# Attention pair: reciprocals stored in 16-byte pieces, value units summed in PSUM, x loaded one slot earlier

## What was changed

The reciprocals lie in DRAM as (partition, tile) and not as (tile, partition), so the store writes 16 contiguous bytes for each partition; the row that comes back is in the order (query, tile), and VectorE reads it with a stride of four when it scales the product. A value unit is now six products of 128 columns, all three terms of a block adding up in the same 128 columns of PSUM. ScalarE takes the high half from there straight to v_hi (it waits for the last value product that reads v_hi), VectorE subtracts it from PSUM to make v_lo, one slot later, and TensorE's next unit waits for that subtraction. The tile stage and the three GpSimd operations are gone. The load of x, its high and low halves and the copy xr each move to an earlier slot.

```diff
@@ -37,12 +37,10 @@
 
 UNITS = {0: "gn1", 1: "gn2", 2: "v2", 3: "v3", 4: "k0", 5: "k1", 6: "q0", 7: "w0", 8: "q1", 9: "tp0", 10: "w1",
          11: "tp1", 12: "w2", 13: "w3", 14: "v0", 15: "v1"}
-STAGES = 4
-STAGE = {name: n % STAGES for n, name in enumerate(UNITS[s] for s in range(SLOTS) if UNITS[s][0] in "vw")}
-X_SLOT = 7
-X_LO_SLOTS = (8, 10)
-XR_SLOT = 3
-XS_SLOT = 4
+X_SLOT = 6
+X_LO_SLOTS = (7, 9)
+XR_SLOT = 1
+XS_SLOT = 2
 H_SLOT = 2
 H_LO_SLOTS = (3, 4)
 RES_SLOTS = (5, 9)
@@ -199,14 +197,13 @@
         k_hi, k_lo = sb("k_hi", [C, N], F32R), sb("k_lo", [C, N], F32R)
         v_hi = [sb(f"v_hi{n}", [P, KB, C], F32R) for n in range(2)]
         v_lo = [sb(f"v_lo{n}", [P, KB, C], F32R) for n in range(2)]
-        stage = sb("stage", [P, STAGES, 2, 2, C])
         e = sb("e", [P, N])
         pair = sb("pair", [P, PAIRS, 2, N], F16)
         pair_t = sb("pair_t", [P, PAIRS, 2 * KB, P], F16)
         et = [sb(f"et{n}", [P, 2, KB, HALF], F32R) for n in range(2)]
         neg_max, den, rden = sb("neg_max", [P, 4]), sb("den", [P, 2, GROUP]), sb("rden", [P, 2, GROUP])
         rden_row = sb("rden_row", [P, 2, HALF])
-        rden_dram = nc.dram_tensor("rden_dram", (2, GROUP, P), F32).ap()
+        rden_dram = nc.dram_tensor("rden_dram", (2, P, GROUP), F32).ap()
 
         stats, mean_var, gmv = sb("stats", [C, 2, 6]), sb("mean_var", [C, 2]), sb("gmv", [C, 2])
         dev, dev2, gvar, gvar_eps, rstd = (sb(n, [C, 1]) for n in ("dev", "dev2", "gvar", "gvar_eps", "rstd"))
@@ -250,8 +247,6 @@
         s_theta = sem("theta_hi_ready")
         s_direct = sem("unit_hi_lo_ready")
         s_phi = sem("phi_twice")
-        s_sum = sem("values_summed")
-        s_split_hi = sem("values_hi")
         s_split = sem("values_split")
         s_xhi = sem("x_hi_ready")
         s_xsplit = sem("x_split")
@@ -306,8 +301,7 @@
 
                 sp.wait_ge(s_rden_row[g], 16 * before(same_group(first), it, first))
                 sp.sem_inc(s_carrier)
-                sp.dma_start(rden_dram[g].rearrange("t q -> q t"), rden[:, g, :],
-                             allow_slow_non_contiguous=True).then_inc(s_rden_dram[g], 16)
+                sp.dma_start(rden_dram[g], rden[:, g, :]).then_inc(s_rden_dram[g], 16)
 
             def reciprocals_in(it, s):
                 first = s - 6
@@ -319,7 +313,7 @@
                 sp.wait_ge(s_taken, or_none(n - 1))
                 sp.sem_inc(s_carrier)
                 sp.dma_start(rden_row[:, g, :],
-                             rden_dram[g].rearrange("t q -> (t q)").partition_broadcast(P)).then_inc(s_rden_row[g], 16)
+                             rden_dram[g].rearrange("q t -> (q t)").partition_broadcast(P)).then_inc(s_rden_row[g], 16)
 
             def image_loads(it, s):
                 i = it.i
@@ -439,6 +433,7 @@
 
                 pe.wait_ge(s_evac, before(unit_at, it, s))
                 pe.wait_ge(s_direct, before(direct_at, it, s))
+                pe.wait_ge(s_split, before(values_at, it, s))
                 if name == "gn1":
                     pe.wait_ge(s_mv, before(gn1_at, it, s) + 1)
                     mm = pe.matmul(m_ps[:, 0:2], group_avg[:, :], mean_var[:, :], start=True, stop=True)
@@ -457,10 +452,8 @@
                     if name[0] in "vw":
                         for b in range(2):
                             px = slice((2 * part + b) * P, (2 * part + b + 1) * P)
-                            pe.matmul(m_ps[:, 2 * b * C:2 * (b + 1) * C], hi[:, px],
-                                      w[:, :, :].rearrange("p a c -> p (a c)"), start=True, stop=False)
-                            mm = pe.matmul(m_ps[:, 2 * b * C:(2 * b + 1) * C], lo[:, px], w[:, 0, :],
-                                           start=False, stop=True)
+                            mm = product(m_ps[:, b * C:(b + 1) * C], [(hi[:, px], w[:, 0, :]), (lo[:, px], w[:, 0, :]),
+                                                                      (hi[:, px], w[:, 1, :])])
                     else:
                         px = slice(half * HALF, (half + 1) * HALF)
                         mm = product(m_ps[:, :], [(w[:, 0, :], hi[:, px]), (w[:, 0, :], lo[:, px]),
@@ -517,9 +510,10 @@
                     nc.scalar.activation(phi2[D:C, 0, cols], m_ps[D:C, :], ACT.Identity,
                                          bias=vec_ready[D:C, 0:1]).then_inc(s_evac, 1)
                 elif name[0] in "vw":
-                    act.wait_ge(s_split, or_none(before(values_at, it, s) + 1 - STAGES))
-                    nc.scalar.activation(stage[:, STAGE[name], :, :, :],
-                                         m_ps[:, :].rearrange("p (b t c) -> p b t c", b=2, t=2),
+
+                    act.wait_ge(s_pv, or_none(before(group_at, it, 0 if name[0] == "w" else PHASE if s > PHASE else -PHASE)))
+                    nc.scalar.activation(v_hi[int(name[0] == "w")][:, 2 * half:2 * half + 2, :],
+                                         m_ps[:, 0:2 * C].rearrange("p (b c) -> p b c", b=2),
                                          ACT.Copy).then_inc(s_evac, 1)
                 else:
                     act.wait_ge(s_scores, before(tile_at, it, 0))
@@ -677,7 +671,9 @@
                     m = before(lambda g: out1_at(g) and (g - OUT_LAG) // GROUP % 2 == half, it, s)
                     dve.wait_ge(s_store[half], 16 * m)
                 to = x1 if here(out0_at, it, s) else y_sb
-                nc.vector.tensor_tensor(to[:, cols], o_ps[:, :], rden_row[:, g, :], ALU.mult).then_inc(s_taken, 1)
+                nc.vector.tensor_tensor(to[:, cols].rearrange("c (t q) -> c t q", t=GROUP),
+                                        o_ps[:, :].rearrange("c (t q) -> c t q", t=GROUP),
+                                        rden_row[:, g, :].rearrange("c (q t) -> c t q", t=GROUP), ALU.mult).then_inc(s_taken, 1)
 
             def outputs(it, s, half):
                 cols = slice(half * HALF, (half + 1) * HALF)
@@ -702,9 +698,14 @@
 
             def unit_lo(it, s):
                 s = s - 1
+                name = UNITS[s % SLOTS]
+                if here(values_at, it, s):
+                    hi, lo = (v[int(name[0] == "w")][:, 2 * int(name[-1]):2 * int(name[-1]) + 2, :] for v in (v_hi, v_lo))
+                    dve.wait_ge(s_evac, before(unit_at, it, s) + 1)
+                    nc.vector.tensor_tensor(lo, m_ps[:, 0:2 * C].rearrange("p (b c) -> p b c", b=2), hi.bitcast(F32),
+                                            ALU.subtract).then_inc(s_split, 1)
                 if not here(direct_at, it, s):
                     return
-                name = UNITS[s % SLOTS]
                 cols = slice(int(name[-1]) * HALF, (int(name[-1]) + 1) * HALF)
                 if name[0] == "t":
                     dve.wait_ge(s_theta, before(tp_at, it, s) + 1)
@@ -809,24 +810,6 @@
                     pool.wait_ge(s_xhi, before(x_at, it, s))
                     rest(x_lo[:, cols], xs[:, cols], x_hi[:, cols], s_xsplit)
 
-            def split_values(it, s):
-                if not here(values_at, it, s - 1):
-                    return
-                name = UNITS[(s - 1) % SLOTS]
-                n = before(values_at, it, s - 1)
-                total, part = (stage[:, STAGE[name], :, t, :] for t in range(2))
-                pool.wait_ge(s_evac, before(unit_at, it, s - 1) + 1)
-                nc.gpsimd.tensor_tensor(total, total, part, ALU.add).then_inc(s_sum, 1)
-
-                pool.wait_ge(s_pv, or_none(before(group_at, it, 0) if name[0] == "w"
-                                           else before(group_at, it, PHASE if s > PHASE else -PHASE)))
-                layer = int(name[0] == "w")
-                hi, lo = (v[layer][:, 2 * int(name[-1]):2 * int(name[-1]) + 2, :] for v in (v_hi, v_lo))
-                pool.wait_ge(s_sum, n + 1)
-                scaled(hi, total, 1.0, 1.0, ALU.mult, ALU.mult).then_inc(s_split_hi, 1)
-                pool.wait_ge(s_split_hi, n + 1)
-                rest(lo, total, hi, s_split)
-
             def outputs(it, s):
                 first = s - OUT_LAG
                 half = first // GROUP % 2
@@ -841,7 +824,6 @@
                 for s in range(SLOTS):
                     casts(it, s)
                     inputs_lo(it, s)
-                    split_values(it, s)
                     outputs(it, s)
                     group_norm(it, s)
 
```

## What the kernel has to compute

```python
# block 0: theta, phi: 64 channels, values are x itself
f = softmax(einsum('ndq,ndk->nqk', theta(x), phi(x)) * 64 ** -0.5)
x1 = x + conv1x1(einsum('nqk,nck->ncq', f, x), W_fuse, b_fuse)
# block 1: group norm, then q, k, v: 128 channels
h = group_norm(x1, 32 groups)
a = softmax(einsum('bic,bcj->bij', q(h), k(h)) * 128 ** -0.5)
y = x1 + conv1x1(einsum('bcj,bij->bci', v(h), a), p_w, p_b)
```

## Where the time went without the edit

| what | before |
|---|---|
| median of three runs | 2479.89 us (2476.52 to 2480.52) |
| profiled execution's own time | 2480.26 us |
| its span | 2478.5 us |
| granted TensorE clock, mean | 0.904 |
| busy: TensorE (PE) / VectorE (DVE) / ScalarE (ACT) / GpSimd (POOL) | 1926.6 / 1587.0 / 1570.7 / 1538.9 us |
| DMA packets | 909238, of them 871457 under 512 bytes |
| DMA transposes pair_t<-pair | 384, median 4.7 us to landing |
| PE waiting for x_lo from POOL (line 771) | 106.2 us |
| value unit on ACT: stage<-m_ps, 128x512 | 256 times, 596 ns |
| value unit on POOL: sum / v_hi / v_lo, 128x256 | 256 times, 738 / 405 / 759 ns |
| DVE remainder of a q unit from PSUM, 128x512 | 64 times, 742 ns |

### Its profile

The page is one execution under the profiler, slowest core; times in us unless marked ns, Lnnn a source line. Parts: engine busy times, 40 slices in busy tenths (PEclk is TensorE's granted clock), DMA queues, the critical chain, the costliest instruction groups (busy, mean ns, idle before and its releaser), DMA issues.

```text
span 2478.5 us, 33388 instructions
## 1 busy us (share of the span) xinstructions
PE 1926.6 (78%) x8388; PEld 1525.2 (62%) x8388; DVE 1587.0 (64%) x1706; ACT 1570.7 (63%) x2281; POOL 1538.9 (62%) x1605
## 2 busy tenths in 40 slices
PE   5778778787878777787777787877787777877876
PEld 4656666566666666666666565666666666666654
DVE  4656666666676666666666665766666666756653
ACT  4656667666666666566666666666666666766643
POOL 3566656667566666557665666665666665665654
PEclk8888899899899899898998998998988899988988
DMA  5699999999999999999999999999999999999994
GB/s 89 88 123 124 108 116 130 117 112 121 124 116 114 128 118 105 124 120 116 111 123 121 116 117 128 115 114 125 120 108 122 126 107 125 128 110 111 122 99 81
DMA packets 909238, 286.32 MB, mean 116 GB/s; under 512 B 871457, under 2 KB 872353, under 8 KB 909217
## 3 DMA queue, kind: packets, MB, share of 16 engines
q1 hardware_dynamic: 909216, 286.08, 97.5%
HBM read 50.86 MB, written 17.04 MB: 27 GB/s over the span
## 4 chain that ended last, share of the span: by engine, by line
DMA 50%; SPq 36%; issue 8%; PE 3%; ACT 1%; POOL 1%; DVE 1%; POOLq 0%; DVEq 0%; ACTq 0%
DMA rden_dram<-rden 47%; SPq L296 28%; DMA pair_t<-pair 2%; SPq L351 2%; SPq L321 2%; SPq L341 1%; PE s_ps L372 1%; SPq L331 1%; PE o_ps L372 1%; DMA xs<-in_x 1%; PE s_ps L408 0%; PE m_ps L372 0%; POOL et L755 0%; ACT et L576 0%; ACT s_ps L565 0%
## 5 line engine op out<-in xcount | busy, mean ns | idle before, releaser
L755 POOL TENSOR_SCALAR et<-pair_t 128x2048 fp32r<-128x2048 f16 x384 | 733.3, 1910 | 756.4 <-DMA pair_t<-pair 752.9
L372 PE MATMUL o_ps<-et,v_hi 128*128 128x512 f32 x2048 | 821.7, 444 | 183.2 <-POOL v_lo L771 154.5
L631 DVE TENSOR_REDUCE neg_max<-s_ps 128x1 f32<-128x1024 f32 x512 | 623.1, 1217 | 430.8 <-PE s_ps L372 419.2
L372 PEld LDWEIGHTS o_ps<-et,v_hi 128*128 128x128 f32 x2048 | 425.8, 208 | 279.1 <-POOL v_lo L771 145.9
L648 DVE SCALAR_TENSOR_TENSOR pair<-s_ps,pair 128x1024 f16<-128x1024 f32 x384 | 467.7, 1218 | 48.0 <-ACT pair L588 46.8
L588 ACT ACTIVATE pair<-s_ps 128x1024 f16<-128x1024 f32 x384 | 392.9, 1023 | 102.1 <-DMA pair_t<-pair 84.1
L372 PE MATMUL o_ps<-et,v_lo 128*128 128x512 f32 x1024 | 437.5, 427 | 0.0
L565 ACT ACTIVATE s_ps<-s_ps,neg_max 128x1024 f32<-128x1024 f32 x384 | 416.7, 1085 | 19.9 <-DVE neg_max L631 13.8
L372 PE MATMUL s_ps<-phi,theta 128*128 128x512 f32 x1024 | 324.8, 446 | 8.1 <-DMA phi<-phi 4.8
L642 DVE SCALAR_TENSOR_TENSOR et<-s_ps,et 128x1024 fp32r<-128x1024 f32 x128 | 156.8, 1225 | 223.3 <-ACT et L576 220.4
L372 PEld LDWEIGHTS s_ps<-phi,theta 128*128 128x128 f32 x1024 | 228.0, 224 | 65.1 <-issue 5.3
(11 more groups left out here) (89 smaller groups left out, 2477.3 us busy)
## 6 DMA issues: line engine op xcount, KB each, us to landing
rden_row<-rden_dram SPq DMA_DIRECT2D x128, 256.0 KB, 5.0
xs<-in_x SPq DMA_DIRECT2D x32, 512.0 KB, 4.3
phi<-phi SPq DMA_DIRECT2D x64, 256.0 KB, 4.6
out_y<-y_sb SPq DMA_DIRECT2D x64, 256.0 KB, 2.5
pair_t<-pair SPq DMA_TRANSPOSE x384, 4.7
rden_dram<-rden SPq DMA_DIRECT2D x128, 2.0 KB, 10.1
w_f<-in_w_fuse_t SPq DMA_DIRECT2D x1, 64.0 KB, 2.7
ident_sb<-in_ident SPq DMA_DIRECT2D x1, 64.0 KB, 2.2
```

Source lines behind the costliest of these rows:

```text
L372: mm = pe.matmul(out, lhs_t, rhs, start=start and n == 0, stop=stop and n == len(terms) - 1)
L631: nc.vector.tensor_reduce(neg_max[:, t % 4:t % 4 + 1], s_ps[:, part(t), :], AX.X, ALU.max, negate=True).then_inc(s_max, 1)
L755: return nc.gpsimd.tensor_scalar(*args)
```

## Timing with the edit

New time over old: 0.8848, so faster.

The changed kernel took 2192.61 us (median of four runs, 2191.47 to 2196.24) against 2478.77 us before in the same set: a ratio of 0.8848, 95% interval 0.8833 to 0.8864, or 286 us less. It became faster, as forecast, but it took 193 us more than the 2000 us forecast and lies outside the range.

The account below looks back on a forecast made before the run. The SyncE queue's store wait set the pace; removing 840 to 970 us leaves its chain 1500 to 1640, so TensorE bounds: 1926.6 us at 92 to 95% gives 2030 to 2095, clock possibly returning some. Predicted 2000 us, range 1890 to 2120.

Parts of the forecast that it names:

- The main cause: SyncE queue: waiting for the reciprocal store's landing sets the pace; 16-byte pieces take 840 to 970 us from this chain.
- The forecast of 2.5 to 3.5 us for the landing: Reciprocal store as 128 pieces of 16 bytes: lands in 2.5 us, up to 3.5 behind transposes, instead of 10.1.
- The next limit: TensorE, once the store wait is gone: busy time 1926.6 us at 92 to 95% gives 2030 to 2095 us.
- two stretches of 9 us during a store: TensorE with a store in flight and other engines' work ready: busy 8.51 of 9.00 and 8.75 of 9.50 us.
- slack of VectorE: Stretches behind the stores: TensorE idle over a third of the time, VectorE (DVE) with slack in all of them.
- VectorE's sum: VectorE gains 256 subtractions of some 0.4 us, 100 us, and would be 85% busy in 2000 us.
- The value units' price on TensorE: Value units on TensorE: keep their 768 columns and gain two weight loads each, with no visible cost.
- GpSimd: The three passes for sum, high and low part leave GpSimd, about 487 us off the path.
- The early x: Earlier load of x: removes part of TensorE's waits for x_lo, 106 us in all.
- The other side: Value-subtraction waits behind VectorE's maxima add over 5 us per period, giving about 2600 us; called unlikely, slower at 0.02.

## Afterwards

### Why the time fell, but to 2193 us and not to 2000

**The main cause, right.** The prediction held that the landing of the reciprocal store, waited for in the order of the SyncE queue, set the pace, and that 16-byte pieces take the wait away. With this layout alone in the kernel before, it took 2163.6 us on a chip on which the kernel before took 2333.3 (2478.8 in the first measurement); with everything else changed but not this, 2355.4. From the kernel before to the changed one the queue's wait for the store fell from 866.8 to 3.5 us, and its landing from 10.1 to 1.4 us. The load on the DMA engines fell too, but the transposes landed hardly sooner (4.4 us after 4.7), which speaks for the wait and not the load. The forecast of 2.5 to 3.5 us for the landing was too high, without effect: by either figure the queue's chain is shorter than the time that the engines need.

**The next limit, wrong.** This is the step that made the forecast miss. The prediction took TensorE alone as the next limit and its busy time, 1926.6 us, at the 92 to 95% that it reached in two stretches of 9 us during a store, less something for the clock: 2000 us. TensorE's busy time did fall, to 1882.5 us, and its mean clock rose to 0.968, but it is busy for 86% of 2190 us. The two stretches were among the fullest of the kernel before and don't show the steady state. Right behind the first of them, in 1218.0 to 1223.0 us, TensorE was busy 3.17 of 5.00 us and VectorE 4.20; the prediction read this as slack of VectorE, but VectorE was the fuller of the two there.

Without the stall TensorE and VectorE limit in turn, slot by slot: in one iteration, cut into 17 stretches of about a slot each, the larger of the two busy times adds up to 65.1 of 68.0 us, TensorE's alone to 59.9. Two runs on one chip, on which the changed kernel took 2190.6 us, bear this out. Cutting some 184 us of busy time from VectorE took 99 us off the kernel (2092.1 us); the mean clock rose from 0.969 to 0.977 with it, worth some 20 us of the 99, an estimate. Taking 235 us of products off TensorE made it slower (2239.1 us). TensorE was thus not the limit by itself, and VectorE's slack wasn't there to be spent. ScalarE has 14% of the chain that ended last and no run cut its work, so its part is open.

**VectorE's sum, too low.** The 256 subtractions were forecast at 100 us and measured 106.5. Left out was the strided read of the reciprocal row: 1.06 us an operation against 0.68, 49 us in 128, worth about 28 us of the kernel's time (2162.4 us without it, on another chip). Left out too was that the addition of x would grow, from 0.90 to 1.28 us in the mean of 64, 24 us. VectorE's busy time went from 1587.0 to 1735.1 us, less than the sum of the three, as consecutive operations overlap in part.

**The value units' price on TensorE, wrong.** "No visible cost" was said of the added weight loads. Before, a unit's four products took 0.41 us from the first start to the next work's start (1209.47 to 1209.88 us in the trace). After, its six took 0.62 us (1205.50 to 1206.12), 0.21 us in each of 256 units or 54 us of TensorE's time. These are short cases: in the median over all units it was 0.42 us before, 0.48 with the reciprocals alone changed, and 0.72 after. The kernel's time shows little of it, some 6 us between the kernel with the reciprocals alone (2163.6 us) and the changed one with x loaded as before (2169.8 us, on another chip). The Trainium skill, "TensorE: Matmul & The Clock Gate", section "LDWEIGHTS (loading the stationary operand)", gives a load's time as its columns over 1.2, an estimate of 107 ns for 128; the trace shows 128-column products with a new weight each starting 0.11 us apart, though it records the load itself as 0.19 us.

**GpSimd, right.** Its 487 us of value work left and gained nothing: the value units and the early x without the short store took 2355.4 us against 2333.3 of the kernel before.

**The early x, wrong.** It was to remove TensorE's 106 us of waits for x_lo. These came from the stall: with the reciprocals alone changed and x in its old slots they are 11.1 us. The move instead costs 21 us: with x put back the changed kernel took 2169.8 us against 2190.6. Why it costs them was not tried. The value units and the move together cost some 27 us, so the reciprocals alone make the better kernel.

**The other side.** TensorE's new waits for the value subtraction were named as the way to a slower kernel, if they added over 5 us to every group of four tiles. In the changed kernel (total, times, longest):

```profile
PEld m_ps L366 <- DVE v_lo L705: 105.7, 116, 1.9
...
PE m_ps L366 <- DVE v_lo L705: 70.0, 96, 2.6
```

A wait ahead of a weight load and the one ahead of its product can be the same stop (at 1209.43 us they were 1.22 and 0.78 us of one), so they are not added up: by either figure it is 0.5 to 0.8 us in each of 128 groups, and by their sum at most 1.4, not 5. With the subtraction cut down by 66 us the kernel took 2175.5 us, some 15 less.

### What to carry to other kernels

When a queue's wait sets the pace, the stretches around it are no picture of what comes after: an engine's fullest stretch isn't its steady state, and waits for others can come from the stall. Before adding up the next limit, go through one iteration slot by slot with the work of each engine and add the larger of the two; here the sum of the larger ones came to 96% of the time, while the larger of the two sums was 88% of it. That was worked out after the result, and shorter stretches bring such a sum closer to the time by themselves. In a kernel that several engines limit in turn, taking work off TensorE can lose time, as its clock may fall when it rests more: here the mean clock went from 0.969 to 0.907.

A store whose rows are single floats is worth rewriting as soon as anything waits for its landing (10.1 against 1.4 us here), and the order of the data then has to be paid where it is read: weigh the strided read on the engine that does it.

### What the runs showed that was not expected

- The landing of the same 2 KB store of 512 single floats was 10.1 us in the first measurement and 9.0 in a later one, in the kernel with everything changed but the store. The kernel before took 2479 us in the first measurement and 2333 and 2338 us in two later ones, while the changed kernel took 2192.6 us in the first and 2190.6 us in the last. What makes the store land faster was not tried.
- 1024 fewer 512-column products, 235 us of TensorE's work, made the kernel 48 us slower, with the mean granted clock at 0.907 and not 0.969.
- An operation of VectorE on 128x512 elements takes 1.06 and not 0.68 us when it reads one of its inputs with a stride of four floats.
- VectorE's addition of x, 128x512 with two inputs from SBUF, took between 0.74 and 1.98 us in the changed kernel. It took 1.83 us where a cast of GpSimd ran beside it (1257.00 to 1258.90 us). Over its 64 executions the three with no work of GpSimd beside took 0.75 us, and those with 0.4 us or more of it 1.44 us in the mean; no run isolated this.
